# Attention probabilities applied to the values in one visit per group of four tiles, in place of two half visits

## The diff under test

The probabilities of a group are applied once, over all 512 columns, behind the fourth tile of the next group. The half visit behind the second tile is gone, and so is the distinction between the groups before and after tile 216. The matmuls, their operands and the order of the key blocks stay.

```diff
-            def apply(u, kb, part):
-
-                alone = u * STEPS + kb * GH >= ALONE
-                if part == 1 and (kb == 0 or alone):
-                    return
+            def apply(u, kb):
+
                 if kb == 0:
                     if u > 0:
                         pe.wait_ge(out_read, u)
                     else:
                         pe.wait_ge(value_ready, 2)
-                if part == 0:
-                    pe.wait_ge(probs_ready, u * STEPS + (kb + 1) * GH)
-                columns = slice(part * N // 2, (part + 1) * N // 2) if kb and not alone else slice(0, N)
+                pe.wait_ge(probs_ready, u * STEPS + (kb + 1) * GH)
                 for at, h in enumerate(SCORE_HEADS):
                     n = u * STEPS + kb * GH + at
-                    done = nc.tensor.matmul(out_ps[32 * h:32 * h + VW, columns], v[:, kb, unit_at(u)[0] * GH + h], probs[:, n % PROBS, columns],
-                                            start=(kb == 0), stop=(kb == CPB - 1 and (part == 1 or alone)))
-                    if part == 1 or kb == 0 or alone:
-                        done.then_inc(probs_used, 1)
+                    nc.tensor.matmul(out_ps[32 * h:32 * h + VW], v[:, kb, unit_at(u)[0] * GH + h], probs[:, n % PROBS],
+                                     start=(kb == 0), stop=(kb == CPB - 1)).then_inc(probs_used, 1)
...
                         before = (u, kb - 1) if kb > 0 else (u - 1, CPB - 1)
-                        if at % 2 and n >= GH:
-                            if before[0] * STEPS + before[1] * GH < ALONE:
-                                apply(*before, at // 2)
-                            elif at == GH - 1:
-                                apply(*before, 0)
-                                if 0 <= n - PROJECT_AT < CPT * GH:
-                                    project_first((n - PROJECT_AT) // GH)
-            for part in range(2):
-                apply(UNITS - 1, CPB - 1, part)
+                        if at == GH - 1 and n >= GH:
+                            apply(*before)
+                            if 0 <= n - PROJECT_AT < CPT * GH:
+                                project_first((n - PROJECT_AT) // GH)
+            apply(UNITS - 1, CPB - 1)
```

## The program it belongs to

```python
q = x @ wq.T + bq; k = x @ wk.T + bk; v = x @ wv.T + bv     # 16 heads of 8, rotary on q and k
scores = einsum('bhqd,bhkd->bhqk', q, k) / sqrt(8)
attn = softmax(scores, axis=-1)
out = einsum('bhqk,bhkd->bhqd', attn, v)
x = layernorm(x + out.transpose(0, 2, 1, 3).reshape(b, s, d) @ wo.T + bo)
x = layernorm(x + relu(x @ W1 + b1) @ W2 + b2)
x = layernorm(x + retention(x))       # 8 heads, rotary, SiLU, decay, group norm
x = layernorm(x + coupling(x))        # three cycles of a small network
```

## Where the time went without the edit

| | |
|---|---|
| time, median of 3 runs | 411.64 us (409.37 to 417.95) |
| profiled execution, slowest core (core 0) | span 410.9 us |
| spans of the 8 cores | 401.8 to 410.9 us |
| mean granted TensorE clock, core 0 | 0.912 |
| PE busy | 365.1 us (89%), 2558 instructions |
| PEld busy | 213.1 us (52%) |
| DVE busy | 259.3 us (63%) |
| ACT busy | 249.5 us (61%) |
| POOL busy | 77.1 us (19%) |

### One profiled run, no edit

The page is one execution under the profiler, slowest core; times in us unless marked ns, Lnnn a source line. Parts: engine busy times, 40 slices in busy tenths (PEclk is TensorE's granted clock), DMA queues, the critical chain, the costliest instruction groups (busy, mean ns, idle before and its releaser), DMA issues. The chain is left out here.

```text
span 410.9 us, 6744 instructions; the slowest of 8 cores (401.8 to 410.9 us)
## 1 busy us (share of the span) xinstructions
PE 365.1 (89%) x2558; PEld 213.1 (52%) x2558; DVE 259.3 (63%) x459; ACT 249.5 (61%) x477; POOL 77.1 (19%) x97
## 2 busy tenths in 40 slices
PE   8698799999999999999996985799999999948770
PEld 3254333333333333333434763589999999947340
DVE  0988989899999999994012144245443564893336
ACT  1299178888888888889983241643445347612432
POOL 1721100010103043201011031332223241312000
PEclk9899889999999999999996896889999999975755
DMA  7100194000000010000000000000000000000000
GB/s 156 61 0 0 42 296 95 4 28 2 29 3 29 3 28 3 27 4 29 3 27 2 0 0 1 2 0 2 2 1 2 0 2 2 0 0 2 1 0 26
DMA packets 10296, 9.38 MB, mean 23 GB/s; under 512 B 4664, under 2 KB 7384, under 8 KB 10136
## 3 DMA queue, kind: packets, MB, share of 16 engines
q1 hardware_dynamic: 10120, 8.95, 8.0%
q10 hardware_dynamic: 144, 0.00, 0.0%
HBM read 8.44 MB, written 0.32 MB: 21 GB/s over the span
## 5 line engine op out<-in xcount | busy, mean ns | idle before, releaser
L439 DVE TENSOR_REDUCE b_half_max<-b_max_ps 128x2 f32<-128x1024 f32 x128 | 151.1, 1217 | 12.9 <-PE b_max_ps L506 12.5
L381 ACT ACTIVATE b_early<-b_score_ps 128x512 f32<-128x512 f32 x240 | 130.4, 602 | 25.9 <-PE b_score_ps L631 16.7
L631 PE MATMUL b_score_ps<-b_q,b_k 64*128 64x512 f32 x240 | 87.9, 453 | 0.6 <-DMA b_q<-b_shift_t 0.6
L506 PE MATMUL b_max_ps<-b_k,b_q 64*128 64x512 f32 x256 | 83.2, 463 | 4.3 <-DVE b_half_max L439 3.1
L558 PE MATMUL b_out_ps<-b_early,b_v 128*9 128x256 f32 (+1 forms) x888 | 76.6, 417 | 2.2 <-ACT b_outs L351 1.3
L631 PEld LDWEIGHTS b_score_ps<-b_q,b_k 64*128 64x128 f32 x240 | 36.9, 188 | 54.0 <-ACT b_early L381 45.3
L506 PEld LDWEIGHTS b_max_ps<-b_k,b_q 64*128 64x128 f32 x256 | 34.1, 188 | 14.0 <-DVE b_half_max L439 8.8
L291 POOL TENSOR_TENSOR held_attended<-b_outs,a_xt 128x512 f32<-128x512 f32 x7 | 8.9, 1276 | 147.7 <-DMA a_xt<-inverse_rows 147.7
L558 PEld LDWEIGHTS b_out_ps<-b_early,b_v 128*9 128x9 f32 x888 | 13.2, 88 | 42.7 <-issue 21.1
L975 ACT ACTIVATE d_qkv<-d_ps 128x256 f32<-128x256 f32 x32 | 12.0, 382 | 31.5 <-DVE d_by_sin L1048 31.5
L1136 DVE SCALAR_TENSOR_TENSOR d_state<-d_state,held_keep,d_ps 128x512 f32<-128x512 f32 x14 | 10.5, 748 | 30.6 <-PE d_ps L1213 29.6
(11 more groups left out here) (194 smaller groups left out, 524.4 us busy)
## 6 DMA issues: line engine op xcount, KB each, us to landing
a_xt<-inverse_rows SPq DMA_DIRECT2D x7, 256.0 KB
held_wqkv<-in_wqkv SPq DMA_DIRECT2D x1, 1536.0 KB, 8.7
a_xt<-in_xT SPq DMA_DIRECT2D x2, 256.0 KB, 4.4
b_early<-in_cos SPq DMA_DIRECT2D x2, 256.0 KB, 7.0
b_early<-in_sin SPq DMA_DIRECT2D x2, 256.0 KB, 7.8
b_q<-b_shift_t SPq DMA_DIRECT2D x32, 4.0 KB
held_w<-in_w SPq DMA_DIRECT2D x2, 256.0 KB, 8.3
held_residual<-in_x SPq DMA_DIRECT2D x1, 512.0 KB, 4.0
```

The source lines that it names most:

```text
L381: nc.scalar.activation(probs[:, n % PROBS], scores_of(n), ACT.Exp, scale=float(1.0 / np.sqrt(np.float32(HD)))).then_inc(probs_ready, 1)
L439: nc.vector.tensor_reduce(half_max[:, u % 2, qb, keys, at - 1:at + 1], max_ps[:, bank - 1:bank + 1], AX.X, ALU.max).then_inc(max_read, 1)
L506: nc.tensor.matmul(max_ps[:, m % MAX_BANKS], q[rows_of(hh), pair_of(j, hh), first:first + P], k_[rows_of(hh), pair_of(j, hh), keys * N:(ke ...
L631: nc.tensor.matmul(scores_of(n), k_[rows_of(h), pair_of(j, h), kb * P:(kb + 1) * P], q[rows_of(h), pair_of(j, h), half * N:(half + 1) * N] ...
```

## Timing with the edit

The edit cost 1.3% of the run time.

The changed kernel took 417.31 us (median of 4 runs, 415.52 to 426.37), the kernel before 410.8 us (median of 4 runs, 409.37 to 417.95). The ratio is 1.013, with a 95% interval of 1.008 to 1.018: slower, by some 5 us (3.3 to 7.3 us; the two medians are 6.5 us apart). Some executions are slower whatever the kernel, with a lower granted clock on the cores of a die (0.855 and 0.868 on two cores in the run of 426.37 us), and the highest run of each kernel, taken for such a one, is left out of the ratio.

A forecast was written before the change was run, and what follows sets the result against it. It took a near balance of VectorE (2.43 us a group), TensorE (2.42) and ScalarE (2.39) as the bound; about 47 changed groups at 0 to +3.3 us, middle about +1.9, gave 413.5 us, range 408.5 to 419.0.

The forecast's parts named there:

- ScalarE would run dry behind the longer visit: Attention groups: three score banks hold three tiles, 1.79 us of ScalarE work, against 1.80 to 1.87 us without a new tile.
- It would be dry for 0.01 to 0.10 us: ScalarE's idle time per changed attention group, making the group 2.40 to 2.49 us in place of 2.42.
- 1.80 to 1.87 us: Stretch without a new score tile: about 0.08 us release, 0.25 to 0.32 to the visit, 0.97 visit, 0.50 next score tile.
- the three tiles' 1.79: ScalarE's work in us on the three score tiles it holds while no new one comes.
- 0.25 to 0.32: Time in us from the start of a group's waiting fourth score matmul to the visit of 512 columns.
- ScalarE would need 0.597 us a tile: Steady attention: 12 exponentials in 7.16 us, 0.597 us each, 2.39 us a group.
- A group would never go under VectorE's 2.43 us: Steady attention: VectorE reads two maximum tiles in 1.217 us, so a group's four need 2.43 us, a floor.
- a balance of three engines: Attention before the change: VectorE 2.43, ScalarE 2.39 and TensorE 2.42 us a group, nearly equal.
- TensorE would save 0.13 us a group: One 512-column visit of 0.97 us replaces two half visits of 0.55 us; little of it can become time.
- 47 groups, +1.9 us in the middle: About 47 of 54 groups before the last stretch are changed, costing 0 to +3.3 us, about +1.9 in the middle.
- The way to the other side: The half visit's wait for an exponential two tiles back goes; TensorE's saving may refill unit-border idle time, giving 408 us.
- its sum of 3.8 us: Possible gain at unit borders in the faster case: 47 groups x 0.08 us.

## Afterwards

### Why the prediction was right in its direction and too low in its size

The main cause: after the change, a group of four score tiles is one closed chain of 2.58 us, where TensorE's own round was 2.42 us. The chain is: exponential 0.60 us, its bank released to the fourth score matmul 0.05, score matmul to visit (the value matmuls of the group before) 0.42, visit 0.98, next score tile written 0.53. With three score banks the fourth score matmul must wait for the group's first exponential, and the whole visit now stands between that matmul and the next group's first score. It is shown from both sides. With half of each exponential left out (0.60 us cut to about 0.38), the group fell to 2.37 us in some groups and 2.44 in others, and the changed kernel took 405.14 us, while the same cut in the kernel before left it at 410.42 us. With VectorE's reductions cut from 1.22 to 0.69 us, the group of the changed kernel stayed at 2.59 us. And with only the place changed, both half visits of 256 columns behind the fourth tile, the kernel took 416.85 us, as good as the 417.31 of the whole change.

- ScalarE would run dry behind the longer visit, since three banks hold only three tiles: right, and the mechanism of the loss.
- It would be dry for 0.01 to 0.10 us, and the group take 2.40 to 2.49 us in place of 2.42: this term was mis-sized. From the end of the exponential to the start of the next group's first one the prediction had 1.80 to 1.87 us; it measured 0.05 + 0.42 + 0.98 + 0.53 = 1.98. (1.87 less the three tiles' 1.79 is also 0.08 and not 0.10, so its own sum ends at 2.47 us.) Nearly all of the miss is the step from the waiting score matmul to the visit, 0.42 us in place of 0.25 to 0.32; the 0.32 was read from a pair of matmuls that did not wait, and no row shows the 0.25. The fourth score matmul's weight load (0.18 us) starts with it, after the wait. In the kernel before, a score matmul that did not wait had its weights loaded 0.23 us ahead of it (load at 152.18, matmul at 152.41) and its visit 0.32 us behind it. The changed kernel with the exponentials cut shows both: 0.43 us to the visit where the load started with the matmul, 0.32 us where it had started 0.17 us ahead. The Trainium skill ("TensorE: Matmul & The Clock Gate", section "Step-by-step: what each phase is for") says that weight loads are pulled ahead of matmuls in flight, when their row groups do not conflict or the load goes to the background weight buffer. The trace agrees for a free tile behind another score or maximum tile. The load of the tile that waits for its bank started only when the bank was free (160.12), and the load of the first score tile behind a visit started with its matmul too (161.51 and 161.52), although its bank had been free since the group's second exponential ended (159.96 + 0.59 = 160.55).
- ScalarE would need 0.597 us a tile, 2.39 us a group: wrong. That was the pace at which tiles came. Four exponentials in a row took 2.06 us, 0.49 us from start to start, and ScalarE stood dry for 0.52 us a group after the change, not 0.01 to 0.10. The error did not enter the group's time: the sum took three tiles' time off the 1.80 to 1.87 us and added four, so that one exponential of the chain was left in it, and the pace of 0.597 happens to be an exponential's duration of 0.60. That is luck, as the pace itself was misread. The Trainium skill ("ScalarE: Activation LUTs", section "What ACT_TABLE_LOAD costs") puts the overlap of back-to-back activations at about 93 ns; the trace agrees roughly, with 0.60 - 0.49 = 0.11 us.
- A group would never go under VectorE's 2.43 us: wrong. Two reductions took 2.35 us, and with the exponentials cut some groups took 2.37. What bounded the kernel before was not a balance of three engines but TensorE, whose round 0.34 + 0.32 + 0.55 = 1.21 us had no gap: with the exponentials cut there, ScalarE stood idle for 0.55 us in each half group and the round stayed at 1.21 us.
- TensorE would save 0.13 us a group: right, and it was worth more than forecast. With the chain shortened, it showed: 405.14 us against 410.42 for the kernel before with the same cut. The saving goes with turning to the value matmuls once a group in place of twice, not with wider instructions: two half visits back to back took 0.98 us, the same as one whole visit.
- 47 groups, +1.9 us in the middle: in the stretch between the first and the last copy of the attention output lie 40 changed groups, 40 x 0.16 = 6.4 us. The stretch grew by 4.2 us, from 142.7 to 146.9, since the unit borders gave some back. A unit, from one turn of the maxima to the next, went from 171.36 - 150.33 = 21.03 to 175.90 - 154.20 = 21.70 us, that is +0.67 where 7 groups alone make +1.12, so a border gives back 0.45 us. The kernel before waited there for the copy of the output, as the visit of the new unit's first key block stood behind the second tile (160.30, 0.61 us behind a score matmul that elsewhere had its visit 0.32 us behind); in the kernel after that visit stands two tiles later and follows its score matmul in 0.42 us. That the border's gain is all due to this was not tried by itself.
- The way to the other side, a wait of the first half visit for an exponential only two tiles back, which the change takes away: in the kernel before that wait cost nothing, as the round stayed at 1.21 us with the exponentials cut. The borders did give time back, but less than the groups lost. The 0.08 us a group in its sum of 3.8 us is read from no row.
- The time: 413.5 us forecast in a range of 408.5 to 419.0, 417.31 us measured, a ratio of 1.013 with an interval of 1.008 to 1.018. It lies within 2% as was most likely, on the side forecast, with about three times the loss.

Left open: the loss of whole runs is about 5 us and the stretch explains 4.2; the rest is within the interval and was not followed. No kernel with a fourth score bank was run, so that three banks are what closes the chain rests on the order of the matmuls and on the wait before the fourth score matmul. The runs with shortened instructions were not made beside a new run of the changed kernel.

### What to carry to other kernels

When work is gathered into one longer visit, look for the ring of buffers around it: add up the way from a release (bank free) through the visit to the next release, with the waiting matmul's own weight load, and compare it with the period; here 2.58 against 2.42 us. The duration of an instruction in a row of others is not its pace: take the time from start to start in a stretch where the engine has work queued. A long visit pays when the consumer is quick enough: once half of each exponential was left out, the kernel with the whole visit took 405.14 us and the one with the half visits 410.42, a gain of 1.3%. More score banks may do the same; that was not tried.

### What the runs showed of the hardware

- Two reductions of 128 x 1024 that were both ready started 1.13 us apart, while each lasted 1.22 us.
- The eight value matmul instructions of a half visit (256 columns) took 0.55 us to the next score matmul, but 16 of them in a row took 0.98 us, as did 8 of 512 columns. So a second turn from score matmuls to value matmuls and back cost 2 x 0.55 - 0.98 = 0.12 us, and twice the number of instructions nothing.
- The weight load of a score matmul that had waited for its bank started with the matmul, and the visit came 0.42 us behind it; where the load had started 0.17 to 0.23 us ahead, the visit came 0.32 us behind.
